# A graph network's edge records: indirect writes issued one at a time and early, and half of them moved into the edge MLP

## The diff under test

The 272-byte writes begin once their slots are known, without waiting for the last counted tile, and each waits for the landing of the one before. The first refill of the record buffer gets its column inside VectorE's tile loop, behind tile 72; the second behind the last of the weight sums. The 8-byte writes move into the edge MLP, one behind each tile's gathers, each waiting for the one before; their two source tiles live longer in SBUF, and the MLP's ring of gathered rows goes from 10 to 9 buffers.

```diff
+        rec5_src = sb("rec5_src", [P, ET, 2], F32)
+        slot_row = sb("slot_row", [P, 2, ET], I32)
...
-                sp.wait_ge(sem("sorted0"), 16 * ET)
                 sp.wait_ge(sem("sorted1"), 16 * ET)
...
-                def scatter(d, t, rec):
+                def scatter(t, rec):
+                    if t:
+                        pool.wait_ge(sem("sorted1"), 16 * t)
                     nc.gpsimd.indirect_dma_start(
-                        out=(rec5_dram, rec3_dram)[d], out_offset=bass.IndirectOffsetOnAxis(ap=slot_row[:, d, t:t + 1], axis=0),
-                        in_=rec, in_offset=None).then_inc(sem(f"sorted{d}"), 16)
+                        out=rec3_dram, out_offset=bass.IndirectOffsetOnAxis(ap=slot_row[:, 1, t:t + 1], axis=0),
+                        in_=rec, in_offset=None).then_inc(sem("sorted1"), 16)
...
                 pool.wait_ge(sem("slot_row1"), 1)
-                pool.wait_ge(sem("slot_row0"), 1)
-                pool.wait_ge(sem("counted"), ET)
                 for p in range(3):
                     if p:
                         pool.wait_ge(sem("rec_set"), 3 + p)
                     for t in range(SUB):
-                        scatter(1, SUB * p + t, rec3_src[:, t, :])
+                        scatter(SUB * p + t, rec3_src[:, t, :])
                     if p < 2:
                         pool.wait_ge(sem("sorted1"), 16 * SUB * (p + 1))
                         pool.dma_start(rec3_src[:], a["edge_rec"][:, part_of(p + 1), :]).then_inc(sem(f"rec3_in{p + 1}"), 16)
-                        for t in range(ET // 2 * p, ET // 2 * (p + 1)):
-                            scatter(0, t, rec5_src[:, t, :])
-                for d in range(2):
-                    pool.wait_ge(sem(f"sorted{d}"), 16 * ET)
+                pool.wait_ge(sem("sorted1"), 16 * ET)
+                pool.wait_ge(sem("slot_row0"), 1)
...
                     if t in SUM2_AT:
                         sum2(SUM2_AT.index(t))
+                    if t == 72:
+                        later_records(1)
...
                 for n in range(done, 2 * NB):
                     sum2(n)
-                later_records(1)
+                later_records(2)
...
-                later_records(2)
                 nc.vector.tensor_tensor(all_edges[:], counts[0], counts[1], ALU.add).then_inc(sem("all_edges"), 1)
...
-            GOT3, LAG3, HOT3, TURN_GROUP = 10, 3, 2, 4
+            GOT3, LAG3, HOT3, TURN_GROUP = 9, 3, 2, 4
...
+                def scatter5(t):
+
+                    if t:
+                        pool.wait_ge(sem("sorted0"), 16 * t)
+                    nc.gpsimd.indirect_dma_start(
+                        out=rec5_dram, out_offset=bass.IndirectOffsetOnAxis(ap=slot_row[:, 0, t:t + 1], axis=0),
+                        in_=rec5_src[:, t, :], in_offset=None).then_inc(sem("sorted0"), 16)
+
                 for t in range(-LAG3, NS):
                     if t + LAG3 < NS:
                         gather_i(t + LAG3)
                     if t >= 0:
                         add_j(t)
+                    if 0 <= t < ET:
+                        scatter5(t)
+                pool.wait_ge(sem("sorted0"), 16 * ET)
```

More of the change, by code:

```diff
@@ L196, in gnn_stack @@
             rec3_src = sb("rec3_src", [P, SUB, REC], F32, early)
-            rec5_src = sb("rec5_src", [P, ET, 2], F32, early)
             place = sb("place", [P, 2, ET], F32, early)
-            slot_row = sb("slot_row", [P, 2, ET], I32, early)
             etype = slot_row[:, 0, :]
```

## The program it belongs to

```python
h = relu(layernorm(x)); x = x + L0(h)   # two relational layers, weights mixed from 30 bases
h = relu(layernorm(x)); x = x + L1(h)   # normalized adjacency, two dense products
h = relu(layernorm(x)); x = x + L2(h)   # edge MLP
h = relu(layernorm(x)); x = x + L3(h)   # last layer
# L2, per edge
m = mish(mish([h[src], h[dst], edge_attr] @ W1 + b1) @ W2 + b2)
agg = segment_sum(m, dst, 625); u = mish([h, agg] @ W3 + b3); layernorm(h + u @ W4 + b4)
# L3, per edge
m = relu([h[src], h[dst]] @ W.T + b); out = segment_sum(m, src, 625)
```

## The kernel as it stood

| | |
|---|---|
| median of 3 runs | 1353.46 us (1350.07 to 1354.62) |
| profiled execution | 1354.88 us, span 1353.1 us, mean granted TensorE clock 0.952 |
| TensorE busy (matmul) | 1223.4 us, 90% |
| VectorE / ScalarE / GpSimd busy | 786.7 / 550.9 / 496.9 us |
| indirect writes of records | 168, 1053 ns each on GpSimd, first at 232.4 us, last at 464.9 us |
| DMA share 0 to 100 / 100 to 200 / 200 to 300 us | 0.81 / 0.79 / 0.59 |
| TensorE busy in 300 to 420 us / 464 to 520 us | 120 of 120 / 56 of 56 us |

### Profiler output for the unedited kernel

How to read it: one execution, slowest core, us unless ns; L and a number is a source line. 1 busy time by engine, 2 the same in 40 slices (tenths; PEclk the granted TensorE clock), 3 DMA queues, 4 the chain that set the end, 5 groups by cost and what they waited for, 6 DMA issues and landing times. The chain is left out here.

```text
span 1353.1 us, 15190 instructions
## 1 busy us (share of the span) xinstructions
PE 1223.4 (90%) x4887; PEld 653.2 (48%) x4913; DVE 786.7 (58%) x1522; ACT 550.9 (41%) x947; POOL 496.9 (37%) x441
## 2 busy tenths in 40 slices
PE   7897898799999998899999999999999773879994
PEld 3433433344444444555555555555554541435552
DVE  4764753957043042377777777777777146226663
ACT  1121212101101112577777777777777120115552
POOL 1000001777777501744444444444420000037660
PEclk9998899899999998799999999999999787889997
DMA  9698685747010213944444444444420100036662
GB/s 344 234 339 335 245 283 167 274 143 233 28 31 7 87 50 122 281 95 95 95 94 94 94 95 94 94 94 94 94 39 1 63 0 0 0 116 204 184 184 70
DMA packets 59333, 175.85 MB, mean 130 GB/s; under 512 B 12374, under 2 KB 12918, under 8 KB 52473
## 3 DMA queue, kind: packets, MB, share of 16 engines
q0 software_dynamic: 32496, 76.65, 24.3%
q1 hardware_dynamic: 26760, 98.23, 20.4%
HBM read 160.32 MB, written 14.52 MB: 129 GB/s over the span
## 5 line engine op out<-in xcount | busy, mean ns | idle before, releaser
L1168 PE MATMUL PS<-w,hidT 128*128 128x512 f32 x696 | 314.3, 594 | 0.0
L540 POOL DMA_INDIRECT rec_scratch<-rec_src,slot_row x168 | 176.9, 1053 | 277.3 <-PE PS L274 226.4
L1168 PEld LDWEIGHTS PS<-w,hidT 128*128 128x128 f32 x696 | 132.0, 190 | 133.5 <-issue 126.2
L1007 POOL DMA_INDIRECT pair_sum<-table_i,counts_rec x87 | 84.9, 976 | 264.8 <-PE PS L1151 194.1
L1015 POOL DMA_INDIRECT pair_sum<-table_j,counts_rec x87 | 145.5, 1673 | 28.3 <-issue 25.9
L1103 ACT ACTIVATE grow<-PS 128x512 f32<-128x512 f32 x174 | 104.1, 598 | 122.7 <-PE PS L1151 88.3
L1108 ACT ACTIVATE grow<-grow,two 128x512 f32<-128x512 f32 x174 | 124.8, 717 | 4.9 <-DVE grow L1046 4.9
L1046 DVE SCALAR_TENSOR_TENSOR grow<-grow 128x512 f32<-128x512 f32 x174 | 120.5, 693 | 6.0
L268 PE MATMUL PS<-is_src,is_dst 128*128 128x512 bf16 x395 | 105.2, 395 | 20.0 <-DVE is_src L577 17.3
L316 PE MATMUL PS<-w_rel,hT 128*128 128x512 f32 x240 | 107.6, 604 | 13.2 <-DMA w_rel<-w_scratch 11.5
L1113 ACT ACTIVATE grow<-grow 128x512 f32<-128x512 f32 x174 | 109.6, 630 | 5.5
(11 more groups left out here) (208 smaller groups left out, 1747.0 us busy)
## 6 DMA issues: line engine op xcount, KB each, us to landing
ring<-basis_rows SPq DMA_DIRECT2D x48, 1024.0 KB, 7.3
ring<-basis_low SPq DMA_DIRECT2D x30, 512.0 KB, 5.1
w_scratch<-stage SPq DMA_DIRECT2D x96, 32.0 KB
rec_scratch<-ring POOLq DMA_DIRECT2D x2, 1496.0 KB, 14.6
counts_rec<-rec_scratch SPq DMA_DIRECT2D x1, 2992.0 KB, 10.0
rec_scratch<-rec_src,slot_row POOLq DMA_INDIRECT x168, 2.2
root<-L_gnn_root SPq DMA_DIRECT2D x2, 1024.0 KB, 7.9
w_rel<-w_scratch SPq DMA_DIRECT2D x1, 2048.0 KB, 9.9
```

Source lines behind the costliest of these rows:

```text
L540: nc.gpsimd.indirect_dma_start(out=(rec5_dram, rec3_dram)[d], out_offset=bass.IndirectOffsetOnAxis(ap=slot_row[:, d, t:t + 1], axis=0), in ...
L1007: nc.gpsimd.indirect_dma_start(out=pair_sum[:, t % GOT3, :], out_offset=None, in_=tables[0][0], in_offset=bass.IndirectOffsetOnAxis(ap=idx ...
L1168: m = nc.tensor.matmul(o, hidT[:, t % 2, k * P:(k + 1) * P], w2[:, k, :], start=False, stop=(k == KT - 1), skip_group_check=True)
```

## Expected

The prediction took TensorE to bound the kernel nearly everywhere the change acts. Its terms, -1.5 at the first product, +1.5 at tile 72 and +1 in the MLP, gave +1 us on 1353.5, thus 1354.5 us, range 1347 to 1364.

## Timing with the edit

The kernel needs nearly the same time, 0.41% more.

The changed kernel takes 1357.88 us (median of 42 runs, 1349.11 to 1367.84) against 1352.79 us (42 runs, 1348.36 to 1357.39): a ratio of 1.0041, 95% interval 1.0028 to 1.0054. It is slower by some 5 us, and its runs spread over 19 us instead of 9 (standard deviation 4.7 against 2.1 us).

The account below looks back on a forecast made before the run.

Parts of the forecast that it names:

- the case of 0.28: Whole kernel: the outcome that the change makes it slower, beyond the 0.3% band; chance 0.28.
- an earlier end of the writes: Before the MLP: finishing record writes earlier removes nothing from the path, as TensorE's table products set the phase change.
- The gain at the first product: TensorE's 11.52 us wait for the mixed weights: with at most one write beside their load, 1 to 2 us less.
- The wait at tile 72: VectorE's tile loop: 28 writes take 110 to 140 us, column due at 172 to 202 us; costs 0 to 4 us.
- the time of a write in the chain: Paced early writes: 4 to 5 us each alone in traffic, against a 5.4 us median with several under way.
- The slack of some 8 us: Tile 72: VectorE is 4 tiles ahead and waits 6.08 us for TensorE, so lateness up to some 8 us costs little.
- The MLP's start: MLP's first tiles: a write waiting for its predecessor can hold GpSimd back, costing 0 to 3 us in all.
- The far case: Tile 72: paced writes over 6 us each, 28 end at 222 us, wait about 40 us, kernel 1383 us.

## Looking back

### Why the prediction of no change was nearly right, and which term was too small

**The main cause.** The change makes VectorE, in the middle of the loop that feeds TensorE's edge counting, wait for a refill of the record buffer that is itself behind 28 indirect writes made one at a time. In the profiled execution VectorE stood still for 14.69 us at tile 72. It was about four tiles ahead, so only a part reached TensorE: it stood 3.46 us, ran slower just after (granted clock 0.68 and 0.75 in the two stretches of 3 us from 204 us, 1.00 there before), and went from 0.65 us ahead of the kernel before to 4.55 us behind, 5.2 us in all. Nothing gave them back before the end of the MLP (4.9 us late there). With only the two record columns moved to other places in VectorE's order, and the rest of the change kept, the kernel took 1354.32 us, against 1357.88 us changed and 1352.2 to 1352.8 us before; compared at equal granted clock (by a line of time against mean clock through the 29 runs of the kernel before) it lies 0.1 us over that kernel, the changed one 4.7 us. With the wait eight tiles sooner it took 1372.46 us, VectorE stood 25.87 us and counting ended 19.05 us late. The cause of the loss is shown from both sides.

**The outcome against the forecast.** The prediction was 1354.5 us, within a range of 1347 to 1364, with a chance of 0.50 for a change under 0.3% and 0.28 for a slower kernel. The kernel took 1357.88 us, slower by 0.41%, thus the case of 0.28. The sum had a gain of 1.5 us at the first product, a loss of 1.5 us at tile 72 and one of 1 us in the MLP. The first and the third did not come and nearly cancel, which is luck; what is left of the miss is the term of tile 72.

**That an earlier end of the writes gains nothing** was right. TensorE sets the end of this phase: GpSimd's idle time before the MLP grew from 66.99 to 130.58 us, and the MLP still began 4.43 us later.

**The gain at the first product** (1.5 us less wait for the mixed weights) did not come. TensorE waited 11.52 us for that load before and 11.21 us after; with only the 8-byte writes moved into the MLP, where the other writes run unpaced beside that load as before, it was 12.45 us, and with early unpaced writes, of which none runs beside it, 11.14 us. So unpaced writes beside this load cost 0.3 to 1.3 us between these executions, and nothing that the medians show.

**The wait at tile 72** was named as the first risk and priced at 0 to 4 us, 1.5 us in the sum. Its mechanism was right and its size was off: it cost 5.2 us in the trace and about 4 us in the medians. The step that failed is the time of a write in the chain. The prediction took the 5.4 us that a write needed to land in the kernel before, in 232 to 260 us with several under way, and supposed that a write alone would need 4 to 5 us. The trace after shows 5.3 us from one write to the next on the mean of all 28, and 5.9 us at the median; four of them, in gaps of the loads, took 2.4 to 2.8 us. So the 28 took 148.9 us and not 110 to 140. A second error hid a part of this: the prediction let the writes start at 54 us, when the slots of the 8-byte records are known, but those of the 272-byte records are known at 45.83 us in the kernel before, and the first write left at 48.1 us. The refill's column came at 203.7 us, just past the 172 to 202 us that the prediction gave, 14.7 us after VectorE needed it; had the chain begun at 54 us, the column would have come some 6 us later still, by my estimate from these numbers. The slack of some 8 us was right: of the 14.69 us some 9.5 did not reach TensorE.

Why being alone did not help can be read from the views of the records' landing times. In the changed kernel, one write at a time, the median was 5.7 us in 50 to 100 us and 5.5 us in 100 to 200 us, and 2.2 us in 300 to 420 us:

```profile
DMA to landing us min/median/max: 2.2/5.7/7.4
DMA to landing us min/median/max: 2.2/5.5/6.1
...
DMA to landing us min/median/max: 2.2/2.2/5.6
```

The DMA engines were busy 0.76, 0.89 and 0.76 of the time in the three stretches of 50 us from 50 to 200 us, with 1 MB loads, and 0.05 in 350 to 400 us. The stretch from which the 5.4 us came was less loaded (0.66). The nearest to equal traffic is 237 to 247 us, which in both kernels holds the load of the mixed weights (DMA share 1.02 before and 0.83 after, by the view): eight writes with several under way (before), then two alone (after):

```profile
DMA to landing us min/median/max: 4.3/5.8/6.5
DMA to landing us min/median/max: 6.1/6.1/6.2
```

In 252 to 260 us, with the DMA engines busy 0.22 and 0.20 of the time, the medians are 2.7 us before and 2.3 us after. So beside loads a write alone landed no sooner than one of several, and what set its time was the loads; with two writes alone in the like stretch that is thin, but the 27 writes alone in 50 to 200 us, at 5.5 to 5.7 us, point the same way. The Trainium skill, in "DMA: Bandwidth & Descriptors", section "Queues, rings and completion order", says that each DMA engine takes turns between the queues it has work for, a whole packet at a time. The trace fits so far as a write lands about 3 us later when loads are under way, though these are in another queue. That it passes a part of their backlog is not shown: a 1 MB load itself lands 7.5 us after its issue, at the median of the whole execution.

**The MLP's start** was given 1 us. With the 8-byte writes alone moved into the MLP the kernel took 1351.97 us, a ratio of 0.9999 (0.9984 to 1.0013). In the changed kernel's trace GpSimd does stand 3.25 and 1.66 us for landed writes in the first tiles, and TensorE waits 0.52 us more for the second tile; the median shows none of it. The steady MLP is unchanged, since GpSimd had 2.66 us to spare per tile and a write takes 1.00 us and a gap of 0.3.

**The far case** (1383 us, if paced writes needed over 6 us each) did not come, as they needed 5.3 us, but it supposed the same mechanism, and that was right in kind: the runs of the changed kernel reach 1367.84 us, 10 us over its median, where no run of the kernel before is more than 5 us over its own. With the wait out of the tile loop the highest of 12 runs is 1358.06 us. The granted clock does not explain the long runs: at a mean clock of 0.951 seven executions of the changed kernel took 1358.13 to 1365.80 us, three of the kernel before 1356.27 to 1357.10 us. That the long runs are those in which the writes land later still is argued from this, not seen: no long run was profiled.

**What stays open.** With the tile loop free of the wait the kernel is still at 1.0010 (0.9991 to 1.0029), and with unpaced early writes at 1.0016 (0.9999 to 1.0033). At equal granted clock the first has no loss left (0.1 us, give or take 1.0), and the second has 2.6 us (0.7): there the writes leave every 1.3 us beside the loads of the bases, and TensorE waits 2.62 us for a basis, as it does nowhere in 48 to 236 us in the kernel before. So paced early writes cost nothing that can be seen, unpaced ones probably 2 to 3 us. This comparison was made after the runs, and none was made to test it.

### What to carry to other kernels

A chain of small DMAs that wait for one another goes at the landing time in traffic, here 5.3 us each beside 1 MB loads against 2.45 us beside none; multiply that by the length of the chain before an engine on the critical path is made to wait for its end. An in-order engine that feeds the bottleneck a few tiles ahead is the wrong place for such a wait: put it where that engine idles anyway, which here takes one moved line. And a wait that is met only just in time shows in the spread of the runs: look at that as well as the median.

### What the runs showed of the hardware that was not expected

Beside a large load the landing time of a 128-record indirect write hardly depends on how many others are under way (5.8 us at the median with several, 6.1 and 6.2 us for two alone, both in 237 to 247 us), and with the DMA engines busy about 0.2 of the time it is 2.3 to 2.7 us. A stop of TensorE cost more than its length here: it stood 3.46 us at tile 72 and lost 5.2 us, with the granted clock at 0.68 and 0.75 in the 6 us from 204 us on; and with the wait eight tiles sooner it stood 17.32 us and lost 18.8 us. And executions of nearly the same program meet TensorE's clock differently: the first four transposes of the MLP took 0.60 us in some profiles and 1.09 us in others, and the MLP as a whole 515.2 or 519.0 us, so that one profile against one other says little about differences under 4 us in this kernel.
